# One attention layer on eight cores: key block 1 copied instead of lifted, masks of two chunks on TensorE, and a new order

### What is the reference?

```python
Q, K, V = (split_heads(x @ w, 16) for w in (qw, kw, vw))
score = einsum('bhqd,bhkd->bhqk', Q, K) / sqrt(256)
score = score - 1e10 * (1 - tril)                      # causal
attn = einsum('bhqk,bhkd->bhqd', softmax(score), V)
x = layernorm(x + merge_heads(attn) @ ow)
xd, wd = dequant(mx_quantize(x)), dequant(mx_quantize(weight))
x = layernorm(x + xd @ wd.T + bias)
```

### Which lines change?

Three things. Keys 512 to 1023 (block 1) of the first two head pairs are no longer lifted; their block is projected for all head pairs first and copied to the rows of all four pairs (the name `LIFTED` is now the number of key blocks that are lifted). The diagonal pieces of chunks 0 and 2 get their mask by a second matmul for each half, of an identity with 256 columns of the mask, and VectorE then takes one plain maximum. And the constants of `plan` are others, among them a price of 108 ns for a score's matmul in place of 60, so that the order of all items is another.

```diff
+LIFTED = 1
-PE_COLUMN, PAIR_OF_PASSES, PV_COLUMN, PV_FIXED, SWITCH = 0.4515, 858, 1.67, 20, 95
+PE_COLUMN, LOAD_WEIGHTS, PAIR_OF_PASSES, PV_COLUMN, PV_FIXED, SWITCH = 0.4555, 108, 858, 1.67, 20, 110
-LIFT_LEAD, K_LEAD, Q_LEAD = 15000, 30795, 21554
+LIFT_LEAD, K_LEAD, Q_LEAD = 15000, 29462, 12155
-EARLIER, LATER = {"waiting": 378, "urgent": 853, "piece": 166, "score": 61, "pv": -27}, 759
-WAKE_TIME, WAKE_MARGIN, LATER_FRONT, SPACING = 215, 100, -74, 0
-MASKED = ()
-BEHIND, LEAD = 2424, 1474
+EARLIER, LATER = {"waiting": 414, "urgent": 304, "piece": 166, "score": 18, "pv": 25}, 87
+WAKE_TIME, WAKE_MARGIN, LATER_FRONT, SPACING = 215, 100, 207, 0
+MASKED = (0, 2)
+BEHIND, LEAD = 4000, 1474
 # plan()
-    jobs = [*lift("k", 0, 1), *lift("k", 1, 0, 1), *asked(0, 0), *keys(0, 0), *v(0), ...
+    jobs = [*lift("k", 0, 1), *keys(0, 0)[1:], *asked(0, 0), *keys(0, 0)[:1], *v(0), ...
-        return first, ("lift", "k", kc, d) if g == 0 and kc < 2 else ("stack", oc, kc)
+        return first, ("lift", "k", kc, d) if g == 0 and kc < LIFTED else ("stack", oc, kc)
-                landed[t] = done["stack", ...] = dma(low, STACK_TIME if oc + i else STACK_HALF)
+                landed[t] = done["stack", ...] = dma(low, STACK_HALF if oc + i + b == 0 else STACK_TIME)
-        at = act_on(pe(score_ready(), max(PE_COLUMN * cols, 60 * count)), cols)
+        at = act_on(pe(score_ready(), max(PE_COLUMN * cols, LOAD_WEIGHTS * count)), cols)
 # build()
-            return TERMS * (PAIRS if (oc, kc // 2) == (0, 0) else 1)
+            return TERMS * (PAIRS if oc == 0 and kc < LIFTED else 1)
-            return lifted("k", kc, d) if g == 0 and kc < 2 else (stacked[oc][kc], ...)
+            return lifted("k", kc, d) if g == 0 and kc < LIFTED else (stacked[oc][kc], ...)
-                    if oc + i == 0:
+                    if oc == 0 and kc < LIFTED:
                         for d in range(PAIRS, OCP):
                             load(k_st[oc][rows, d, keys]..., parts[t][d:P:OCP, part]..., stacked[oc][kc])
```

More of the change, by code:

```diff
@@ L196, in plan @@
     v = lambda i: [("v", i, b) for b in range(2)]
-    jobs = [*lift("k", 0, 1), *lift("k", 1, 0, 1), *asked(0, 0), *keys(0, 0), *v(0), *v(1), *keys(0, 1), *asked(0, 1), *v(2), *v(3),
+    jobs = [*lift("k", 0, 1), *keys(0, 0)[1:], *asked(0, 0), *keys(0, 0)[:1], *v(0), *v(1), *keys(0, 1), *asked(0, 1), *v(2), *v(3),
             *asked(1, 0), *keys(1, 0), *asked(1, 1), *keys(1, 1)]
@@ L314, in do_job @@
             if t == "k":
-                landed[t] = done["stack", oc, 2 * i + b] = dma(low, STACK_TIME if oc + i else STACK_HALF)
+                landed[t] = done["stack", oc, 2 * i + b] = dma(low, STACK_HALF if oc + i + b == 0 else STACK_TIME)
                 flat.append(("stack", *item[1:]))
@@ L729, in keys_ready @@
             oc, d = divmod(g * PAIRS + p, OCP)
-            return lifted("k", kc, d) if g == 0 and kc < 2 else (stacked[oc][kc], copies(oc, kc) * LANDED)
+            return lifted("k", kc, d) if g == 0 and kc < LIFTED else (stacked[oc][kc], copies(oc, kc) * LANDED)
         def run(parts):
```

### Where does the old version spend its time?

One profiled execution on the slowest core, in us unless ns is written; L12 is line 12 of the kernel. 1 busy time (PEld: TensorE's weight loads), 2 busy tenths in 40 slices (PEclk: granted clock), 3 DMA queues, 4 the chain that ended last, 5 costly groups with the idle time before them and its releaser, 6 DMA issues. The chain is left out here.

```text
span 338.7 us, 5697 instructions; the slowest of 8 cores (333.3 to 338.7 us)
## 1 busy us (share of the span) xinstructions
PE 319.1 (94%) x2002; PEld 189.7 (56%) x2002; DVE 251.6 (74%) x517; ACT 188.1 (56%) x386; POOL 94.4 (28%) x126
## 2 busy tenths in 40 slices
PE   6799999999999999999999999999999878999784
PEld 2238676656665454666564456576645544665552
DVE  6536387978989889889697976757777389756764
ACT  1333423454754766557486776776767546657313
POOL 9803113325241000243310024330003413313432
PEclk9899999999999999999999999999999999999899
DMA  5942232782961000055376000000000000000001
GB/s 103 241 167 100 105 108 79 122 152 42 109 96 48 3 3 0 2 80 62 51 94 188 0 2 0 5 0 2 0 2 0 5 0 1 2 33 31 3 0 62
DMA packets 12556, 17.80 MB, mean 53 GB/s; under 512 B 1840, under 2 KB 6448, under 8 KB 12528
## 3 DMA queue, kind: packets, MB, share of 16 engines
q1 hardware_dynamic: 12528, 17.44, 24.7%
HBM read 8.65 MB, written 3.15 MB: 35 GB/s over the span
## 5 line engine op out<-in xcount | busy, mean ns | idle before, releaser
L1132 ACT ACTIVATE probs<-psum 128x512 f32<-128x512 f32 (+4 forms) x302 | 149.8, 560 | 74.6 <-PE psum L954 72.2
L1267 DVE TENSOR_REDUCE tops<-psum 128x2 f32<-128x1024 f32 x96 | 114.2, 1222 | 28.2 <-PE psum L922 27.0
L954 PE MATMUL psum<-q_st,k_st 128*128 128x512 f32 (+7 forms) x432 | 106.7, 342 | 0.2 <-DMA q_st<-shift_rows 0.2
L922 PE MATMUL psum<-k_st,q_st 126*128 126x512 f32 (+1 forms) x320 | 102.6, 409 | 1.2 <-DMA k_st<-parts_k 0.6
L954 PEld LDWEIGHTS psum<-q_st,k_st 128*128 128x128 f32 x432 | 69.9, 189 | 36.8 <-ACT probs L1132 18.9
L1262 DVE CUSTOM_DVE_ANT_0 psum<-psum,edge 128x512 f32<-128x512 f32 (+1 forms) x128 | 68.4, 585 | 16.8 <-PE psum L922 16.2
L1405 POOL TENSOR_TENSOR probs<-probs,cut 128x256 uint32<-128x256 uint32 x64 | 47.7, 752 | 117.0 <-ACT probs L1132 115.2
L975 PE MATMUL psum<-probs,v_st 128*17 128x512 f32 (+7 forms) x864 | 75.5, 439 | 2.2 <-POOL probs L1405 1.7
L922 PEld LDWEIGHTS psum<-k_st,q_st 126*128 126x128 f32 x320 | 53.7, 189 | 38.7 <-issue 16.7
L975 PEld LDWEIGHTS psum<-probs,v_st 128*17 128x17 f32 x864 | 16.6, 95 | 25.1 <-issue 9.5
L1262 DVE DVE_READ_ACCUMULATOR2_ANT tops<- 128x1 f32 x128 | 18.1, 142 | 0.0
(11 more groups left out here) (84 smaller groups left out, 216.0 us busy)
## 6 DMA issues: line engine op xcount, KB each, us to landing
k_st<-parts_k SPq DMA_DIRECT2D x18, 256.0 KB, 5.8
q_st<-q_parts SPq DMA_DIRECT2D x42, 64.0 KB, 2.7
xT<-in_x_t SPq DMA_DIRECT2D x4, 512.0 KB, 11.3
q_parts<-parts_q SPq DMA_DIRECT2D x4, 512.0 KB, 2.7
xqT<-in_xq_t SPq DMA_DIRECT2D x2, 512.0 KB, 8.9
x_res<-in_x_own SPq DMA_DIRECT2D x1, 1024.0 KB, 5.9
k_st<-parts_k SPq DMA_DIRECT2D x12, 64.0 KB, 2.2
out<-x_res SPq DMA_DIRECT2D x3, 256.0 KB, 2.2
```

Source lines behind the costliest of these rows:

```text
L922: last = nc.tensor.matmul(slot(item)[:, half, :keys], q_st[:TOP_ROW, n % QBUFS, p, half, at:at + P], k[:TOP_ROW, pair, kc * CH:kc * CH + k ...
L954: last = nc.tensor.matmul(slot(use)[:, 0, at * cols:(at + 1) * cols], k[:, pair, kb * P:(kb + 1) * P], q_st[:, n % QBUFS, p, half, columns ...
L1132: nc.scalar.activation(probs[:, s % PROBS, h + 1 - n:h + 1, columns(s)], slot(use)[:, 0, :n * cols].rearrange("p (h q) -> p h q", h=n), AC ...
L1267: last = nc.vector.tensor_reduce(top, slot(item)[:, :, :keys], AX_X, ALU.max)
```

### How long did it take before?

| what | value |
|---|---|
| time, median of 3 runs | 337.42 us (336.48 to 337.52) |
| profiled execution, its own time | 340.44 us |
| its span, slowest core (all cores) | 338.7 us (333.3 to 338.7) |
| granted TensorE clock, by core | 0.986 to 1.000 |
| TensorE busy | 319.1 us, 94% |
| VectorE busy | 251.6 us, 74% |
| ScalarE busy | 188.1 us, 56% |
| GpSimd busy | 94.4 us, 28% |

### What was expected?

The prediction took TensorE to bound the kernel where the change acts, with VectorE close behind. Its terms summed as -3.5 + 4.0 - 1.5 - 0.4 = -1.4 us, giving 336.0 us, range 333.2 to 339.2.

### What happened to the run time?

Faster: a run takes 0.62% less time than it did.

| | before | after |
|---|---|---|
| time, median of 20 runs | 337.58 us | 336.0 us |
| ratio after to before | | 0.9938, 95% interval 0.9919 to 0.9956 |
| profiled execution, its own time | 340.44 us | 334.3 us |
| its spans, all cores | 333.3 to 338.7 us | 330.5 to 332.5 us |
| TensorE / VectorE busy, slowest core | 319.1 / 251.6 us | 318.1 / 247.2 us |

The account below looks back on a forecast made before the run.

Parts of the forecast that it names:

- Removing two lifts frees 3.5 us of TensorE, on the path: TensorE's front: two of four key lifts removed, worth at most 4.4 us, taken as 3.5 with input wait partly inside.
- The mask matmuls cost TensorE 4 us: TensorE: 32 added mask matmuls of 256 columns, at most 189 ns each or 6.0 us, taken as 4.
- VectorE's relief is up to 8 us, 1.5 of them on the path: VectorE: about 0.5 us saved per wide diagonal piece, up to 8 us over 16; 1.5 us counted as gained.
- Masks together, +4.0 - 1.5 = +2.5 us: Front and score stream: mask matmuls add 4.0 us on TensorE, VectorE's relief gives back 1.5 us on the path.
- The 0.4 us that it booked to an earlier start of the pieces: Front: a gain of 0.4 us from the front starting its pieces earlier, added to VectorE's relief.
- The copied keys cost nothing: Front: copied keys land about 5.8 us after issue, six pieces over keys 0 to 511 run meanwhile; counted as nothing.
- The prediction's rival: Masks cost 6 us, VectorE's relief is idle time, pieces over keys 512 to 1023 wait: about 339.5 us; slower 0.27.
- The new order is worth zero: Order of all items: counted as zero, with the widest uncertainty of the terms.

### Why was the prediction right in its number, and where its steps were not?

The main cause: the two lifts of keys 512 to 1023 are gone from TensorE's front, so the first of the pieces (the matmuls that look for each query's highest score) starts 3.4 us earlier (21.6 to 18.2 us), and the order issues the copy that replaces them early enough that nobody waits for it. Of that, 1.4 us are lost before the first scores, 1.2 of them to the masks of chunk 0 on TensorE; the stream from the first scores to the end of the last values is unchanged (255.7 to 255.6 us). That makes 2.1 us, as much as the timed difference (ratio 0.9938, 0.9919 to 0.9956). The prediction was 336.0 us and 1.4 us faster; measured were 336.0 us and, by the ratio, 2.1 us faster. That the two times are the same figure is luck: the medians lie 1.6 us apart, less than the ratio says.

- **Removing two lifts frees 3.5 us of TensorE, on the path: held.** 3.4 us by the start of the first piece. With the lifts put back into the otherwise same order the kernel took 0.98 points more (3.3 us), and its stream did not get shorter by more than 0.3 us. The reason given for taking 3.5 us and not 4.4 was wrong, though. The 2.3 us of waiting are not inside the row's 8.8 us but ahead of them, and the row is long because it is of the slowest core, where the granted clock was low behind that wait. That core (5), with the clock in the column before the last two:

```profile
14.40 8.79 PE L890 MATMUL psum<-xT,w_k 128*32 128x512 f32 x48 [2.29 <-DMA xT<-in_x_t]
...
14.00:16.00 2.00, 1.60 (x7) 0.42 (x10) 0.87 (x2) 0.00 (x0) 1.64 (x1) 0.65 0.95 312
16.00:18.00 2.00, 2.00 (x12) 0.60 (x9) 0.00 (x0) 0.03 (x1) 0.00 (x0) 0.50 1.06 406
```

  On core 0, at a clock of 1.00, the same four lifts take 7.27 us (1.89 + 5.38), and the two that stay in the kernel after 3.61 us: about 3.6 us for two, which is what the start of the first piece shows.
- **The mask matmuls cost TensorE 4 us: held as work, off as a term of the end.** The mask of a piece is a pair of matmuls, one for each half, and a pair takes 0.24 us from its start to the next instruction's, so all 32 matmuls are 3.8 us. The weight load of 189 ns, from which the prediction took its upper bound, does not set the pace: the pair's two matmuls follow each other within 0.24 us in all. The Trainium skill, TensorE: Matmul & The Clock Gate, section "Part 2: What happens when you issue a matmul", says that the next weights load while the present matmul runs. The trace agrees: on core 0 of the kernel after, the two loads of the first mask pair run from 18.80 to 19.11 us, and the piece's matmuls ahead of the masks from 18.27 to 19.07. The rows of the two loads, 189 ns each, also overlap one another, for together they take 0.31 us.
- **VectorE's relief is up to 8 us, 1.5 of them on the path: the wrong step.** The prediction took a masked piece for two passes of 720 ns and two reads of 141 ns one after the other. But they overlap. VectorE in the kernel before (core 0), a diagonal piece of 256 keys and one of 512:

```profile
66.05 0.42 DVE L1262 CUSTOM_DVE_ANT_0 psum<-psum,edge 128x256 f32<-128x256 f32 x1
66.39 0.14 DVE L1262 DVE_READ_ACCUMULATOR2_ANT tops<- 128x1 f32 x1
66.39 0.47 DVE L1262 CUSTOM_DVE_ANT_0 psum<-psum,edge 128x256 f32<-128x256 f32 x1
66.78 0.14 DVE L1262 DVE_READ_ACCUMULATOR2_ANT tops<- 128x1 f32 x1
...
73.82 0.69 DVE L1262 CUSTOM_DVE_ANT_0 psum<-psum,edge 128x512 f32<-128x512 f32 x1
74.43 0.14 DVE L1262 DVE_READ_ACCUMULATOR2_ANT tops<- 128x1 f32 x1
74.43 0.73 DVE L1262 CUSTOM_DVE_ANT_0 psum<-psum,edge 128x512 f32<-128x512 f32 x1
75.08 0.14 DVE L1262 DVE_READ_ACCUMULATOR2_ANT tops<- 128x1 f32 x1
```

  The read starts together with the next pass, and a pass starts before the one ahead has ended. A piece takes 0.87 us (66.05 to 66.92) where a plain reduction takes 0.69, and 1.40 us (73.82 to 75.22) where it takes 1.22: 0.18 us each, 2.9 us for 16 pieces. The page of the kernel with the same order and the masks on VectorE has VectorE busy for 249.5 us, the kernel after 247.2: 2.3 us.
- **Masks together, +4.0 - 1.5 = +2.5 us: too dear.** With the masks moved back to VectorE in the same order the stretch from the first piece to the first scores is 1.2 us shorter (37.7 to 36.5 us) and the stream the same length (255.6 us); the stretch that holds all masks of chunk 2 is 52.8 us long either way (core 0). By these differences the 1.9 us that TensorE spends on the eight pairs of chunk 2 are paid for by waits it no longer has, and of the 1.9 us in chunk 0 only 0.7 are; the waits themselves were not added up. So the prediction counted VectorE's relief too large and its worth in the stream a little too small, and its total for the masks was 1.3 us above what the marks show. The 0.4 us that it booked to an earlier start of the pieces is not seen as a term of its own.
- **The copied keys cost nothing: true of this kernel, for a reason the prediction did not see.** It compared a landing time of 5.8 us with six pieces. What counts is when the copy is issued, and the one queue issues in order. In the kernel after the copy goes out first, at 17.78 us, and the first piece that reads it starts at 32.31 us without a wait. With the lifts taken out of the old order, and the two key blocks exchanged in it, the copy stood behind the queries' store and loads and was issued at 27.04 us; TensorE stood for 7.86 us there and for 4.10 us at the other block's copy, which the exchange had made late, and the kernel took 351.53 us (ratio 1.0384). The prediction's rival named this wait, but its price of 339.5 us is used up by its other terms (337.4 + 6.0 - 3.5 - 0.4), so the wait stands in it at nothing. The Trainium skill, DMA: Bandwidth & Descriptors, section "Anatomy of one DMA — SWDGE (gpsimd) path", says that DMA engines do not wait on semaphores and any such wait is the issuing sequencer's, before dispatch. The trace of this run shows such a wait on SyncE's queue: it issued the queries' store at 19.66 us, waited 4.2 us for it to land, then issued six loads from 24.30 us on and only then the copy, whose source had been ready since 21.26 us.
- **The new order is worth zero: right for its own length, wrong as a statement on what it carries.** With the masks back on VectorE the kernel takes 36.5 us from the first piece to the first scores and 255.6 us for the stream, against 36.3 (36.0 to 37.4 by core) and 255.7 us before, so by the medians of the cores the new order alone is neither shorter nor longer. What it does is take away a wait of 0.2 to 1.2 us for the negated maxima, which four cores of the kernel before had at the first scores; whether the slowest core gains by that, no run shows. But the gain of the lifts hangs on the order: planned anew with the old constants the kernel without the lifts took 339.11 us (no gain, twice the filler matmuls in its front), and with the masks besides 344.97 us.

So the forecast was near because its term for the lifts was sized well (3.5 us for 3.4, by a wrong reason), and because two errors partly met: masks priced 1.3 us too high, and 0.4 us counted as a gain that is not there. What these leave, with a few tenths in the other stretches, is the 0.7 us by which the gain was forecast too small. What stays open is the 0.2 us between first piece and first scores that the masks do not explain; the cores of the kernel before differ by more than that.

### What carries over to other kernels?

Where one engine is busy throughout, compare marks (first start of each stage, on every core) and not busy shares: a few tenths of a microsecond can be placed that way, when timed runs alone leave an interval of over 1 us. Test a part of a change in a frozen order of items; a planner that plans anew moved the time by up to 8 us and hid effects of 1 to 3. And before work is replaced by a copy, look at where the copy is issued in its queue, not at how long it takes.

### What did the runs show of the hardware?

- A fused add-and-maximum with its accumulator read costs VectorE less than the sum of its rows: 1.40 us for two passes over 512 columns of PSUM whose rows add up to 1.70 (0.69 + 0.73 + 2 x 0.14), against 1.22 us for one maximum over 1024.
- 256-column matmuls with a 128x128 weight load each followed one another at 0.12 us (a pair in 0.24 us), though each of their weight loads lasts 189 ns in the rows.
- Some waits of TensorE cost more than their length, because the granted clock was low behind them. Behind 7.86 us of waiting it was 0.50 for the next 3.2 us, and four projection matmuls took 3.62 us in place of 1.88. Behind 2.29 us of waiting, in the kernel before, it was 0.65 and then 0.50 (14 to 18 us), and four key lifts took 8.79 us in place of the 7.27 of core 0. On core 7 of that kernel the clock stayed at 1.00 behind 2.41 us of waiting (6.7 to 9.15 us), so not every such wait did it.
- Where no core waited for a DMA, all eight took the same time from the first piece to the first scores within 0.1 us (37.7 us in the kernel after, 36.5 to 36.6 with the masks on VectorE). The kernel before, with such a wait on four cores, took 36.0 to 37.4 us. Its first piece itself started up to 4.7 us apart (21.6 to 26.3 us), latest on the core whose key lifts had waited 2.29 us for their input and then ran at the lower clock.
